# Masking the last pair of attention units on TensorE, and adding residual and gate constant in PSUM for the last three batches

**Profiler page.** One profiled execution on the slowest core, in us unless ns is written; L12 is line 12 of the kernel. 1 busy time (PEld: TensorE's weight loads), 2 busy tenths in 40 slices (PEclk: granted clock), 3 DMA queues, 4 the chain that ended last, 5 costly groups with the idle time before them and its releaser, 6 DMA issues.

```text
span 116.6 us, 3243 instructions
## 1 busy us (share of the span) xinstructions
PE 91.7 (79%) x1053; PEld 63.6 (55%) x1061; DVE 73.9 (63%) x303; ACT 55.2 (47%) x155; POOL 69.1 (59%) x143
## 2 busy tenths in 40 slices
PE   0498998689899998989887898435948999999800
PEld 0273544359465564646454564213337999999700
DVE  3446778877476767696969555888344757664510
ACT  1463453750447474656456574426006474747300
POOL 5499869800178686667589779887200345545460
PEclk9999999999999999999999999955799999999995
DMA  2935415423368393999999910010175777700010
GB/s 67 261 100 144 124 45 142 111 74 90 93 239 274 91 366 111 381 388 235 311 370 372 325 68 23 29 46 23 46 177 153 222 226 212 188 34 15 11 42 9
DMA packets 22689, 18.18 MB, mean 156 GB/s; under 512 B 2402, under 2 KB 19716, under 8 KB 22672
## 3 DMA queue, kind: packets, MB, share of 16 engines
q1 hardware_dynamic: 21040, 16.44, 45.6%
q0 software_dynamic: 640, 1.07, 2.6%
q10 hardware_dynamic: 992, 0.46, 1.4%
HBM read 9.36 MB, written 5.72 MB: 129 GB/s over the span
## 4 chain that ended last, share of the span: by engine, by line
PE 36%; DVE 22%; POOL 19%; issue 11%; DMA 6%; ACT 3%; DVEq 0%; POOLq 0%
PE bank L1138 10%; PE bank L1148 8%; DVE nmx L704 7%; POOL pt L471 5%; PE bank L961 4%; POOL rows_out L487 4%; PE bank L965 3%; POOL rstd L406 2%; DMA xt<-in_x_dram 2%; POOL rows L480 2%; PE bank L977 2%; DMA rows_out<-rows,slot 2%; DVE xn L680 2%; ACT pt L595 2%; PE bank L1021 2%
## 5 line engine op out<-in xcount | busy, mean ns | idle before, releaser
L471 POOL TENSOR_SCALAR_AFFINE_SELECT pt<-pt 128x512 f32<-128x512 f32 x32 | 20.3, 634 | 15.6 <-ACT pt L595 15.6
L595 ACT ACTIVATE pt<-bank 128x512 f32<-128x512 f32 x32 | 18.1, 598 | 20.4 <-PE bank L1042 20.4
L704 DVE TENSOR_REDUCE nmx<-bank 128x4 f32<-128x512 f32 x32 | 21.2, 684 | 9.6 <-PE bank L965 9.6
L503 POOL DMA_INDIRECT out_dram<-work_room,gt x12 | 11.8, 979 | 19.2 <-DVE work_room L876 18.9
L641 ACT ACTIVATE work_room<-bank,b1t 128x128 f32<-128x128 f32 x48 | 13.7, 369 | 14.5 <-PE bank L1138 14.5
L977 PE MATMUL bank<-pt,vaug 128*32 128x128 f32 x256 | 13.5, 285 | 0.9 <-POOL pt L473 0.6
L961 PE MATMUL bank<-maskS,identb 128*128 128x512 bf16 x25 | 9.1, 383 | 3.2 <-DVE nmx L704 2.7
L487 POOL DMA_INDIRECT rows_out<-rows,slot x8 | 8.3, 1042 | 2.4 <-issue 2.4
L1138 PE MATMUL bank<-xsT,w1t 128*128 128x128 f32 x64 | 8.6, 277 | 0.9 <-DVE xsT L865 0.9
L984 PE MATMUL bank<-maskS,identb 128*128 128x512 bf16 x30 | 8.8, 437 | 0.6 <-DVE slot L794 0.6
L1039 PE MATMUL bank<-nmT,select_h 64*128 64x128 bf16 x128 | 8.9, 217 | 0.1
(11 more groups left out here) (152 smaller groups left out, 200.3 us busy)
## 6 DMA issues: line engine op xcount, KB each, us to landing
rows_out<-work_room SPq DMA_DIRECT2D x8, 528.0 KB, 4.1
w1t<-in_L_ffn_W_dram SPq DMA_DIRECT2D x8, 256.0 KB, 5.3
w2t<-in_L_ffn_W_dram SPq DMA_DIRECT2D x8, 256.0 KB, 6.0
keys_room<-in_L_ffn_W_dram SPq DMA_DIRECT2D x8, 256.0 KB, 3.3
keys_room<-kpart SPq DMA_DIRECT2D x24, 64.0 KB, 2.1
qst<-qpart SPq DMA_DIRECT2D x21, 64.0 KB, 2.0
xt<-in_x_dram SPq DMA_DIRECT2D x4, 128.0 KB, 3.5
b2t<-in_L_ffn_b_dram SPq DMA_DIRECT2D x1, 512.0 KB, 5.4
```

What stands on the lines that cost most here:

```text
L471: link(nc.gpsimd.affine_select(out=pt[:, n % 4, :, :], in_=pt[:, n % 4, :, :], compare_op=ALU.is_gt, fill=0.0, base=0, pattern=[[0, G], [1 ...
L595: nc.scalar.activation(flat(pt[:, n % 4, :, :]), bT[n % 2][:, :], ACT.Exp, scale=SCALE).then_inc(exp_ok, 1)
L704: nc.vector.tensor_reduce(nmx[:, b, g * G:(g + 1) * G], bS[u % 2][:, :].rearrange("p (h j) -> p h j", h=G), AX_X, ALU.max, negate=True).th ...
```

**Old kernel.**

- median of 3 runs (lowest, highest): 118.97 us (118.67, 119.23)
- the profiled execution's own time: 118.62 us
- its span: 116.6 us
- busy: PE, DVE, ACT, POOL: 91.7, 73.9, 55.2, 69.1 us
- share of the chain that ended last: PE, DVE, POOL, issue, DMA, ACT: 36%, 22%, 19%, 11%, 6%, 3%
- L471, POOL, the select of a unit: 32 times, 634 ns
- L961, PE, the mask of a unit's first scores: 383 ns
- L487, POOL, the scatter of a batch's rows: 8 times, 1042 ns

**Reference program.**

```python
scores = einsum('bihd,bjhd->bhij', qh, kh) * scale      # qh from layernorm(x), kh and vh from ctx
keep = (j < i) | (i == 0) & (j == 0)
probs = softmax(where(keep, scores, -inf))
x = x + einsum('bhij,bjhd->bihd', probs, vh).reshape(B, S, HID) @ W_o + b_o
z = layernorm(x)
gate = softmax(z @ Wg + bg);  e = argmax(gate)
x = x + gate[e] * (silu(z @ W1[e] + b1[e]) @ W2[e] + b2[e])
```

**Change tried.** For the last two units, TensorE adds a transposed mask to the second scores, and the products with the values wait for the exponential instead of a select. For the last three batches TensorE adds the residual and the gate's constant into the bank of the output projection, ScalarE copies the rows out, and ScalarE instead of VectorE negates the gate's maximum; the transposed attention of these batches goes through another bank. The first scores run six units ahead instead of eight, the loop goes to unit 26, and STAGES and LATE have a new order. In the expert tiles the second bias, times the gate's weight, is added to the row before the second matmul ends, and one operation follows it instead of two.

```diff
@@ -51,9 +51,9 @@
 
 STAGES = (
 
-    ("place", 20), ("x2", 12), ("stats", 12), ("lgu", 12), ("weight", 20), ("slot", 20), ("aggr", 12), ("var", 12), ("nmtr", -4),
-    ("nmT", -4), ("osb", 5), ("attr", 9), ("attT", 9), ("pow", 13), ("otr", 6), ("wo", 10), ("lg", 14), ("max", 14),
-    ("nmg", 14), ("which", 14), ("gexp", 15), ("column", 15), ("running", 15), ("rank", 19), ("scatter", 21), ("nmp1", -5), ("rden", 7),
+    ("place", 17), ("x2", 12), ("stats", 12), ("lgu", 12), ("weight", 17), ("slot", 17), ("aggr", 12), ("var", 12), ("nmtr", -2),
+    ("nmT", -2), ("osb", 5), ("attr", 9), ("attT", 9), ("pow", 13), ("otr", 6), ("wo", 10), ("lg", 14), ("max", 14),
+    ("nmg", 14), ("which", 14), ("gexp", 15), ("column", 15), ("running", 15), ("rank", 16), ("scatter", 21), ("nmp1", -3), ("rden", 7),
     ("att", 7),
 )
 
@@ -68,21 +68,24 @@
 FILL_FIRST = 8
 FIRSTS = (1, 2, 4, E)
 XB_SLOTS = 3
-LATE_FROM = (B - LAG) * NG
+AHEAD = 6
+LATE_FROM = UNITS - AHEAD
+
+MASKED_FROM = UNITS - 2
+
+SUMMED = B - 3
 TURN = (0, 2, 1, 3)
 
 
 LATE = [(step.split(":")[0], int(step.split(":")[1])) for step in """
-    x2:3 scores:24 lgu:3 stats:3 pv:22 place:1 exp:24 aggr:3 pv:23 slot:1 var:3 weight:1 weight:2 nmtr:7 exp:25 attr:4
-    rank:2 sel:24 place:2 osb:5 scores:26 slot:2 sel:25 nmT:7 pv:24 attT:4 exp:26 pow:3 otr:5 pv:25 exp:27 sel:26 lg:3
-    rden:5 wo:4 max:3 att:5 scores:28 sel:27 x2:4 lgu:4 pv:26 stats:4 exp:28 which:3 attr:5 scatter:1 aggr:4 pv:27
-    column:3 var:4 exp:29 running:3 nmg:3 rank:3 osb:6 place:3 scores:30 slot:3 sel:28 attT:5 otr:6 gexp:3 exp:30 wo:5
-    sel:29 weight:3 pv:28 rden:6 exp:31 x2:5 sel:30 att:6 pv:29 stats:5 attr:6 lgu:5 aggr:5 sel:31 pv:30 attT:6 var:5
-    wo:6 pow:4 pv:31 x2:6 lgu:6 scatter:2 osb:7 lg:4 stats:6 max:4 aggr:6 which:4 otr:7 nmg:4 column:4 gexp:4 var:6
-    running:4 pow:5 rank:4 rden:7 weight:4 att:7 scatter:3 lg:5 attr:7 place:4 max:5 slot:4 attT:7 which:5 nmg:5
-    column:5 wo:7 gexp:5 running:5 pow:6 rank:5 x2:7 place:5 scatter:4 stats:7 lg:6 aggr:7 max:6 var:7 which:6 slot:5
-    weight:5 column:6 pow:7 lgu:7 running:6 nmg:6 rank:6 gexp:6 scatter:5 lg:7 place:6 max:7 slot:6 which:7 weight:6
-    column:7 nmg:7 running:7 gexp:7 scatter:6 rank:7 place:7 weight:7 slot:7 scatter:7
+    lg:3 scatter:2 scores:26 max:3 which:3 nmtr:7 pv:24 nmg:3 exp:26 column:3 pv:25 running:3 exp:27 otr:5 sel:26 wo:4
+    nmT:7 rank:3 rden:5 gexp:3 sel:27 scores:28 x2:4 att:5 pv:26 stats:4 exp:28 lgu:4 pv:27 aggr:4 place:3 attr:5
+    var:4 exp:29 slot:3 sel:28 weight:3 osb:6 scores:30 sel:29 attT:5 pow:4 pv:28 exp:30 pv:29 scatter:3 lg:4 otr:6
+    exp:31 max:4 which:4 pv:30 nmg:4 column:4 gexp:4 rden:6 pv:31 running:4 att:6 wo:5 osb:7 weight:4 rank:4 attr:6
+    place:4 x2:5 otr:7 slot:4 attT:6 scatter:4 stats:5 wo:6 aggr:5 rden:7 var:5 x2:6 att:7 stats:6 attr:7 pow:5 aggr:6
+    attT:7 var:6 pow:6 wo:7 lg:5 max:5 which:5 x2:7 lg:6 nmg:5 column:5 stats:7 gexp:5 running:5 aggr:7 rank:5 max:6
+    var:7 nmg:6 place:5 pow:7 which:6 gexp:6 slot:5 weight:5 column:6 scatter:5 lg:7 running:6 max:7 rank:6 weight:6
+    nmg:7 which:7 place:6 gexp:7 column:7 slot:6 running:7 scatter:6 weight:7 rank:7 place:7 slot:7 scatter:7
 """.split()]
 
 
@@ -101,7 +104,7 @@
 
         bank = [stack.enter_context(nc.psum_tensor(f"bank{i}", [P, 512], F32)) for i in range(8)]
         bS, bT, bO, bOT, bM0, bM1 = bank[0:2], bank[2:4], bank[4], bank[5], bank[6], bank[7]
-        bK, bQ, bV = (bO, bM0), (bOT, bM1), bT
+        bK, bQ, bV = (bO, bM0), (bOT, bM1), (bM0, bO)
         bH, bY, bX = bank[0:2], bank[2:4], bank[4:6]
 
 
@@ -118,7 +121,7 @@
         bv_s, bo_s, bg_s = sb("bv_s", [P, D]), sb("bo_s", [P, D]), sb("bg_s", [P, E])
 
         ident, identb = sb("ident", [P, P]), sb("identb", [P, P], BF16)
-        maskS = sb("maskS", [P, G, P], BF16)
+        maskS, maskT = sb("maskS", [P, G, P], BF16), sb("maskT", [P, G, P], BF16)
         before = sb("before", [P, P], BF16)
         onesb = sb("onesb", [P, P], BF16)
         iota_e, iota_u = sb("iota_e", [P, E]), sb("iota_u", [P, E], U32)
@@ -178,6 +181,7 @@
         wq_in, wk_in, wv_in, wo_in, wg_in = (sem(n) for n in ("wq_in", "wk_in", "wv_in", "wo_in", "wg_in"))
         bias_in = sem("bias_in")
 
+        maskT_ok = sem("maskT_ok")
         ident_ok, mask_ok, const_ok, vzero_ok = (sem(n) for n in ("ident_ok", "mask_ok", "const_ok", "vzero_ok"))
         pool_chain, dve_chain = sem("pool_chain"), sem("dve_chain")
         nmp0_ok, select_ok = sem("nmp0_ok"), sem("select_ok")
@@ -201,6 +205,7 @@
             sem(n) for n in ("centre_ok", "turn_ok", "turned_ok", "gate0_ok", "wog_ok", "base_ok"))
         nmg_ok, sg_ok, onehot_ok, rank_ok = (sem(n) for n in ("nmg_ok", "sg_ok", "onehot_ok", "rank_ok"))
         earlier_ok = sem("earlier_ok")
+        top_ok, row_ok = sem("top_ok"), sem("row_ok")
         weight_ok, place_ok, slot_ok = sem("weight_ok"), sem("place_ok"), sem("slot_ok")
         blank_ok, blank_in = sem("blank_ok"), sem("blank_in")
         sent, count_ok, eid_ok, b1sel_ok = sem("sent"), sem("count_ok"), sem("eid_ok"), sem("b1sel_ok")
@@ -248,17 +253,17 @@
 
         def rooms(b):
 
-            return bT[0] if b == B - 1 else bS[0] if b == B - 2 else bM0
+            return bT[0] if b == B - 1 else bS[0] if b == B - 2 else bS[1] if b == B - 3 else bM0
 
         def left_by_scores(engine, b):
 
-            if b == B - 2:
+            if b in (B - 2, B - 3):
                 engine.wait_ge(max_ok, UNITS)
             if b == B - 1:
                 engine.wait_ge(exp_ok, UNITS)
 
         def shared(name, b):
-            return b < B - 2 or name in ("nmtr", "nmT")
+            return b < SUMMED or name in ("nmtr", "nmT")
 
         def load_used(engine):
 
@@ -450,6 +455,10 @@
             iota(iota_o[:, :], [[1, NO]])
             iota(row_base[:, :], [[P, NO]], base=P)
             iota(rows[:, :, R_ID].bitcast(I32), [[P, B]], 1).then_inc(const_ok, 1)
+            link(nc.gpsimd.memset(maskT[:, :, :], 0.0))
+            link(nc.gpsimd.affine_select(out=maskT[:, :, :], in_=maskT[:, :, :], compare_op=ALU.is_gt, fill=-BIG,
+                                         base=0, pattern=[[0, G], [1, P]], channel_multiplier=-1))
+            nc.gpsimd.memset(maskT[0:1, :, 0:1], 0.0).then_inc(maskT_ok, 1)
             pool.wait_ge(bias_in, 48)
 
             def first_logits():
@@ -484,6 +493,8 @@
                         pool.wait_ge(blank_in, 16 * (E + 1))
                     pool.wait_ge(weight_ok, b + 1)
                     pool.wait_ge(slot_ok, b + 1)
+                    if b >= SUMMED:
+                        pool.wait_ge(row_ok, b - SUMMED + 1)
                     nc.gpsimd.indirect_dma_start(out=rows_d, out_offset=bass.IndirectOffsetOnAxis(ap=slot[:, b:b + 1], axis=0),
                                                  in_=rows[:, b, :], in_offset=None).then_inc(sent, 16)
 
@@ -611,14 +622,21 @@
                         others((wo_ok, "wo"), (rank_ok, "rank"), (x2_ok, "x2"), (raw_ok, "lgu"), (place_ok, "place"))
                     if b >= 2:
                         act.wait_ge(wo_ok, b - 1)
-                    nc.scalar.copy(attT[:, b % 2, :], rooms(b)[:, 0:P]).then_inc(attT_ok, 1)
+                    nc.scalar.copy(attT[:, b % 2, :], (bM1 if b >= SUMMED else rooms(b))[:, 0:P]).then_inc(attT_ok, 1)
+                if name == "x2" and b >= SUMMED:
+
+                    act.wait_ge(wo_ok, b + 1)
+                    nc.scalar.copy(rows[:, b, 0:D], rooms(b)[:, P:P + D]).then_inc(row_ok, 1)
+                if name == "nmg" and b >= SUMMED:
+                    act.wait_ge(top_ok, b - SUMMED + 1)
+                    nc.scalar.mul(nmg[:, b:b + 1], top[:, b, 0:1], -1.0).then_inc(nmg_ok, 1)
                 if name == "gexp":
                     act.wait_ge(nmg_ok, b + 1)
                     nc.scalar.activation(eg[:, b, :], lg[:, b, :], ACT.Exp, bias=nmg[:, b:b + 1],
                                          accum_out=sg[:, b:b + 1]).then_inc(sg_ok, 1)
                 seen[name] += 1
 
-            for n in range(-NG, LATE_FROM):
+            for n in range(NG - AHEAD, LATE_FROM):
                 if n >= 0:
                     probabilities(n)
                 if n == 0:
@@ -732,14 +750,14 @@
                         dve.wait_ge(attr_ok, b - 1)
                     nc.vector.tensor_tensor(att[:, b % 2, :].rearrange("p (h d) -> p h d", d=HD), ot[:, :, 0:HD],
                                             rden[:, b, :].unsqueeze(2).broadcast_to([P, H, HD]), ALU.mult).then_inc(att_ok, 1)
-                if name == "x2":
+                if name == "x2" and b < SUMMED:
 
                     dve.wait_ge(wo_ok, b + 1)
                     dve.wait_ge(xb_ok, b + 1)
                     if shared(name, b):
                         others((attr_ok, "attr"), (attT_ok, "attT"), (rank_ok, "rank"))
                     nc.vector.tensor_tensor(rows[:, b, 0:D], rooms(b)[:, P:P + D], xb[:, b, :], ALU.add).then_inc(x2_ok, 1)
-                if name == "lgu":
```

(105 more changed lines are left out.)

**Effect.** The kernel now needs 1.9% more time.

The changed kernel took 120.85 us, the median of 4 runs (119.97 to 121.72), against 118.82 us (117.97 to 119.23) for the kernel before beside it: a ratio of 1.0192, with a 95% interval of 1.0146 to 1.0238. The profiled execution took 120.84 us, with a span of 118.8 us instead of 116.6.

A forecast was written before the change was run, and what follows sets the result against it. The prediction took one chain through all engines, narrowest at GpSimd, as the bound from the last scores to the first expert tile. It summed 1.7 + 0.3 + 0.3 = 2.3 us off 118.97, so 116.7 us, range 115.2 to 118.4.

The forecast's parts named there:

- The masked pair lets the last products start 1.0 to 1.6 us earlier: End of attention: without a select, last product starts at about 71.1 instead of 72.67, less two mask matmuls of 0.38 us.
- One scatter is moved ahead of the last selects, so the queue no longer holds the last scatter back: GpSimd's queue before the last scatter: two selects fewer (1.46 us), one scatter of 1.03 us moved ahead of the last selects.
- the last ten selects before as back to back: GpSimd's timeline of the kernel before: last ten selects read as back to back, about 0.73 us each.
- 1.7 us for the last scatter: Claimed joint gain of the masked pair, GpSimd's shorter queue and VectorE's lost operations: last scatter starts 1.7 us earlier.
- VectorE's lost operations are worth 0.2 us: Last three batches: VectorE loses three small operations per batch, ScalarE's copies cost about the same in the chain; 0.2 us.
- The shorter lead gains 0.3 us at the start: Start of attention: first exponential starts before 30.84 us, mostly absorbed because TensorE is busy in nine tenths of the loop; 0.3 us.
- The early bias gains 0.3 us at the end: Expert tiles' end: bias addition of 0.29 us leaves the path from last matmul to last store; 0.3 us.
- The way it could be slower: a lead of six starves the loop: Attention loop: row maxima and TensorE starved, some fourteen pairs of units each wait 0.2 us longer; chance of slower 0.08.
- The price named: Time forecast for the starved loop: 2.8 us lost in all, eating the gain with 1 us on top, about 120.0 us.

**Why the prediction was wrong.**

The prediction was 116.7 us, faster by 2.3 us; measured were 120.85 us, slower by 1.9%.

**The main cause is the order of steps on GpSimd, which the change rewrote along with the rest.** With only that order altered, two scatters put behind the last selects and one behind two powers, the changed kernel took 117.22 us, beside 120.16 us unaltered in the same group of runs; the slowest of its six runs (118.62 us) was 1.49 us below the fastest of the four unaltered ones (120.11). All else of the change stayed: masked pair, sums, shorter lead, early bias. In the trace a step of GpSimd that waits, or that nobody needs yet, holds back all behind it, in two places. (A select sets the masked half of a unit's exponentials to zero. A power makes one over the root of a batch's variance for the layer norm. A scatter needs its batch's slots, the places of its rows in the list.)

- *Two scatters ahead of the selects.* In the changed kernel the scatters of batches 1 and 2 hold GpSimd from 67.04 to 69.34 us, while the exponential of unit 26 is ready at 67.7. The selects of units 26 and 27 come late; their products stand ahead of the last scores in TensorE's order; so the last exponentials come at 73.08 instead of 69.86 us. With these two scatters put behind the selects, the select started at 67.75 instead of 69.34, and the kernel took 119.22 us, 1.0013 of the kernel before instead of 1.018 to 1.019.
- *A scatter ahead of the powers.* GpSimd stands for 2.99 us at the scatter of batch 4, which waits for its slots, and the powers of batches 5 and 6 come behind it; in the kernel before they stood ahead of it, at 74.36 and 76.19 us. The timeline of the changed kernel shows what hangs on that (L778 is what a power waits for, L629 ScalarE's copy of the rows, L785 the gate's logits behind a power, L772 the statistics):

```profile
76.81 0.13 DVE L778 TENSOR_SCALAR ve<-rows 128x1 f32<-128x1 f32 x1
...
77.67 0.15 DVE L778 TENSOR_SCALAR ve<-rows 128x1 f32<-128x1 f32 x1
...
78.56 0.27 ACT L629 COPY rows<-bank 128x128 f32<-128x128 f32 x1 [0.59 <-PE bank L1139]
78.68 0.23 DVE L785 SCALAR_TENSOR_TENSOR lg<-bank,rows,bg_s 128x8 f32<-128x8 f32 x1 [0.86 <-POOL rows L489]
...
79.30 0.21 DVE L785 SCALAR_TENSOR_TENSOR lg<-bank,rows,bg_s 128x8 f32<-128x8 f32 x1
...
79.50 0.29 DVE L772 BATCH_NORM_STATS2 st<-rows 128x6 f32<-128x128 f32 x1
```

Batch 5's variance is ready at 76.94 us, but GpSimd turns to its power only at 78.08. VectorE stands still for 0.86 us until the logits of batch 5 at 78.68, and the statistics of batch 7 come behind them in its order, at 79.50, though the row was copied by 78.83. With the scatter of batch 4 behind the power of batch 6 (and the other two scatters behind the selects), the powers of batches 5 and 6 ran from 75.40 us on and batch 7's started at 77.90, where in the unaltered kernel beside it they started at 77.42 and 79.62.

The Trainium skill, "PSUM — Partial Sum Buffer", section "Engine vs sequencer instructions", says that the queues of ScalarE, VectorE and GpSimd are strict FIFO (first in, first out). The trace agrees: the power that was ready at 76.94 us stood until 78.08 behind a scatter that itself waited 2.99 us.

What each place costs is seen best if the time is counted from the select of unit 24, which stands ahead of all of this; what arose earlier then drops out. The kernel before (its last scatter starts at 81.40 us), and a second profile of the changed kernel, of another execution:

```profile
63.67 0.63 POOL L471 TENSOR_SCALAR_AFFINE_SELECT pt<-pt 128x512 f32<-128x512 f32 x1
```

```profile
64.12 0.64 POOL L480 TENSOR_SCALAR_AFFINE_SELECT pt<-pt 128x512 f32<-128x512 f32 x1 [0.62 <-ACT pt L606]
...
83.20 0.96 POOL L498 DMA_INDIRECT rows_out<-rows,slot  x1 [0.30 <-issue]
```

| profile (starts, us) | select of unit 24 | from there to the last scatter | from there to the last store |
|---|---|---|---|
| kernel before | 63.67 | 17.73 | 30.89 |
| changed kernel, first and second profile | 64.79, 64.12 | 19.07, 19.08 | 30.61, 30.66 |
| two scatters behind the selects | 64.75 | 18.01 | 30.70 |
| and a third behind the powers | 64.46 | 17.04 | 30.45 |
| order unaltered, sums undone | 64.48 | 18.80 | 30.51 |
| old lead and order, masked pair, early bias, no sums | 64.60 | 17.11 | 30.60 |

In the second profile of the changed kernel the middle stretch is 1.35 us longer than before. Two scatters put behind the selects take 1.07 us off, the third behind the powers 0.97. By the ratios this second part is less sure, as the intervals overlap (1.0013, 0.997 to 1.0055, and 0.9931, 0.9878 to 0.9984). These 2.04 us are what the profiles show of the 2.94 us between the medians; where the rest lies is not shown. Nor is the mended order quite the old one: batch 1's scatter, which stood ahead of unit 28's select in the kernel before, is now behind all selects. The kernel before was not run with such an order, so a part of the 2.4% may be more than a loss undone.

Step by step:

1. *The masked pair lets the last products start 1.0 to 1.6 us earlier.* The mechanism was right: before, the last product started 1.73 us behind the end of the exponentials (72.67, 70.94); in the changed kernel the last products start at 74.14 us, as the exponentials end (74.16), right behind the transposes of batch 6 on TensorE. The gain was taken as if the exponentials came as early as before, and they came 3.22 us later. Its lower end was also a slip: 1.57 us (72.67 less 71.1) less two masks of 0.38 each is 0.8 and not 1.0. With the masked pair and the early bias alone, in the old lead and order, the kernel took 118.56 us (0.9971, interval 0.993 to 1.0012): the stretch to the last scatter was only 0.62 us shorter, as two steps of batch 6 stood ahead of the products on TensorE, and unit 24 came 0.93 us later, most of it behind a stretch at half clock.
2. *One scatter is moved ahead of the last selects, so the queue no longer holds the last scatter back.* This is the step that failed, and its sign was wrong: with two scatters put behind the selects the last scatter came 1.07 us earlier, counted from the select of unit 24. I counted how much work GpSimd has left at the end, and not what stands behind the scatter in its new place. It was also two scatters, as batch 1's came into the loop in front of unit 26. I had read the last ten selects before as back to back, but only the last four are, and batch 1's scatter stood ahead of these, at 68.50 us. How the gains add up to 1.7 us for the last scatter was not worked out either. And the end stayed a queue: in the changed kernel, too, the last three scatters start 1.34 and 1.26 us apart behind the power of batch 7.
3. *VectorE's lost operations are worth 0.2 us.* They were worth nothing that shows, and what replaced them cost time; this is a second, smaller part of the loss. With the sums and copies undone the ratio was 1.0067 (1.0022 to 1.0113) against 1.0178 (1.0133 to 1.0223) for the changed kernel, about 1%. The profiles show 0.28 us of that up to the last scatter (18.80 against 19.08): on TensorE the matmuls of the sums stand ahead of a transpose that the slots of batch 4 wait for, and these come 0.69 us later. The rest of the 1% is not placed.
4. *The shorter lead gains 0.3 us at the start.* It gained more at first, and lost it again by unit 24. The first select comes 1.66 us earlier (29.92 against 31.58), the third 0.06 us later (33.73 against 33.67); in the second profile they come 2.01 and 0.61 us earlier. The busy times of the changed kernel by stretch, in the first profile (us, then busy us with instructions of TensorE, its weight loads, VectorE, ScalarE and GpSimd, then the granted clock, the DMA share and GB/s) show what lies between:

```profile
24.00:28.00 4.00, 4.00 (x40) 3.61 (x39) 2.61 (x6) 1.62 (x4) 0.46 (x2) 1.00 0.28 72
28.00:30.00 2.00, 2.00 (x30) 1.59 (x29) 0.69 (x1) 0.82 (x4) 0.08 (x1) 0.77 0.36 98
30.00:32.00 2.00, 2.00 (x10) 1.04 (x11) 1.44 (x4) 0.46 (x1) 1.32 (x4) 0.50 0.36 98
32.00:34.00 2.00, 2.00 (x43) 1.42 (x43) 1.29 (x2) 0.93 (x3) 0.27 (x1) 0.88 0.43 130
```

The granted clock falls from 1.00 (2.4 GHz) to 0.50 (1.2 GHz) while TensorE is busy without a gap. The last two projections of the values, 8 matmuls, took 2.08 us, against 1.16 us for 8 of the same in the kernel before. All seven profiles taken of the changed kernel and its variants fall to about 0.5 once between 27 and 35 us; the one of the kernel before doesn't. Whether its other runs do is not recorded; their mean granted clock lies between 0.925 and 0.967, that of the profiled one is 0.958.

In the second profile unit 16 is still selected 0.80 us earlier than before (51.00 against 51.80). Two places take that. Up to unit 18 it loses 0.63 us: TensorE waits for VectorE 0.73 us in front of a rank's matmuls, which have a new place in the order, and 0.52 us in front of the transpose of an attention, which uses the same bank. Up to unit 24 it loses 0.66 us more: the first scores of the last two units, which the shorter lead moved there, stand ahead of unit 24's second scores from 62.04 to 62.98 us. With the old lead and order the loop keeps its distance to the kernel before (0.91 us at unit 4, 0.93 at unit 24).

5. *The early bias gains 0.3 us at the end.* Right: 0.28 us (30.89 to 30.61 us from the last scatter to the last store), and 0.19 to 0.44 us in the other profiles with it.
6. *The way it could be slower: a lead of six starves the loop.* In part. No pair of units lost 0.2 us each time, but the two places just told lost 1.29 us together. At unit 24 the changed kernel is 0.45 us late in the second profile, and 1.12 in the first, which ran at half clock from 12 to 15 us; only there do the scatters add theirs. (The price named was a slip too: 2.8 us lost against 2.3 gained makes 119.5 us and not 120.0.) With GpSimd's order mended the kernel with the short lead was faster than the one before (ratio 0.9931, 0.9878 to 0.9984).

**What to carry to other kernels.**

When a change rewrites the order of steps, read each engine's new order as a queue: for each long step, ask what stands right behind it, who waits for that, and whether the long step itself waits for something late. Moving work earlier on a full engine is a gain only if nothing urgent stands behind its new place; here one engine's order was worth 2.4%, more than the 0.7% that the change with its order mended gained on the kernel before. And taking a wait away pays only as far as the next thing in line, so check the other engine's order for what becomes the new wait.

**What I had not expected of the hardware.**

A scatter that GpSimd starts from standing still begins well behind what released it: batch 4's slots were ready at 76.32 us and the scatter started at 77.10, 0.78 us later, where a scatter right behind another scatter starts after 0.30 us and right behind a power after 0.20 us. The store next to last shows the same: its rows were ready at 112.39 us and it started at 113.18. So in these cases a queue that ran empty in front of a scatter paid about half a microsecond more. The scatters keep GpSimd itself busy for 1.02 us each. The Trainium skill, "DMA: Bandwidth & Descriptors", section "Latency and other measured facts", gives about 1 us to the first byte for a DMA issued from GpSimd, as the emission overhead. The 1.02 us for which a scatter keeps GpSimd busy are of that size; no run here shows the first byte itself.

The granted clock of TensorE fell to half in the middle of work that the profile shows without a gap, and in the same stretch the earlier start shrank from 1.66 us to nothing (from 2.01 to 0.61 us in a second profile). Of that, 0.92 us are the 8 projections that took 2.08 instead of 1.16 us. What brought the clock down is open; no run here tried it. Another fall, from 12 to 15 us in the first profile alone, came behind a wait of 1.01 us on TensorE; in the second profile the same wait was 0.54 us and the clock stayed at 1.00.
